# Another order of loads, splits and products while cross attention's pipeline fills

## What was changed

Key and query weights are loaded by separate transfers, the keys first, and three quarters have buffers of their own. The first pair is normalised, transposed and split into high and low parts straight from the PSUM banks. Weight quarters are split a turn ahead, and `low_parts(1)` runs in the step that held only `low_parts(0)`. Four of the eight product pairs are made in steps 2 and 3; the others, and the transposes of groups 2 and 3, come in steps 4 to 10, ahead of full turns. The first eight full turns are unrolled and have a `before` each; projections and products wait for their own quarter alone.

```diff
-        raw_qk = [staging[:, n * HALF:(n + 1) * HALF] for n in range(2)]
-        raw_vo = [sb(f"raw_vo{n}", [P, QH * CDIM + QH * HID]) for n in range(2)]
+        S0, S1 = (staging[:, n * HALF:(n + 1) * HALF] for n in range(2))
+        R0, R1 = (sb(f"raw{n}", [P, HALF])[:] for n in range(2))
+        raw_qk = [S0, S1, R1, S0]
+        raw_vo = [R0, S1, R1, S0]
...
-            before(3)
-            with eng.Fori(0, UNITS // (2 * QUADS) - 1) as m:
+            for u in range(2 * QUADS):
+                before(u + 3)
+                body(u, u)
+            with eng.Fori(0, UNITS // (2 * QUADS) - 2) as m:
...
         @block.sync
...
+            load_k(0)
             sp.dma_start(ctx_all[:, 0:NP, :], c_view[:, 0:NP, :]).then_inc(ctx_in[0], 16)
-            load_qk(0)
+            load_q(0)
+            load_k(1)
+            load_q(1)
...
+            load_k(2)
+            load_q(2)
             load_vo(0)
...
         @block.gpsimd
...
             def before(step):
-                low_parts(step)
                 if step == 0:
+                    low_parts(0)
+                    pool.wait_ge(ctx_in[0], 16)
                     pool.wait_ge(consts_set, CONSTS)
+                    keep_ctx(0, 0)
+                    low_parts(1)
+                if step == 1:
                     pool.wait_ge(xT_kept, KH)
                     pool.wait_ge(ctx_kept, 1)
-                    split_pair(0, 0)
...
+                    split_pair(1, 1)
+                    low_parts(2)
+                if step == 2:
+                    pool.wait_ge(ctx_in[1], 16)
+                    low_parts(3)
...
         @block.tensor
...
+            def turn_first():
+                pe.wait_ge(xn_s, 1)
+                for kk, bank in enumerate((bank6, bank1)):
+                    last = pe.transpose(pc(bank, 0), xn[:, 0, kk * P:(kk + 1) * P], ident)
+                last.then_inc(first_xT, 1)
+                pe.wait_ge(ctx_in[0], 16)
+                pe.transpose(pc(bank5, 0), ctx_all[:, 0, :], ident).then_inc(first_ctxT, 1)
...
             def before(step):
                 if step == 0:
-                    turn_ctx(0)
-                    turn_x(0)
+                    turn_first()
+                    turn_x(0, 0, bank6)
+                    turn_x(0, 1, bank1)
+                    turn_ctx(0, bank5)
+                    pe.wait_ge(first_low, KH + 1)
...
                 if step == 2:
+                    pe.wait_ge(xT_kept, 2 * KH)
+                    products(0, 0, bank6)
+                    products(0, 1, bank1)
+                    pe.wait_ge(ctx_kept, 2)
+                    products(1, 0, bank5)
+                if step == 3:
+                    pe.wait_ge(product_low, 3)
+                    products(1, 1, bank5)
+                if step == 4:
+                    pe.wait_ge(product_low, 4)
+                    products(2, 0, bank5)
+                    pe.wait_ge(S["shares_turned_s"], done(1))
+                    products(2, 1, bank6)
+                if step == 5:
+                    pe.wait_ge(product_low, 6)
+                    products(3, 0, bank5)
+                    pe.wait_ge(S["shares_turned_s"], done(2))
+                    products(3, 1, bank6)
+                if step == 6:
+                    pe.wait_ge(product_low, 8)
+                    turn_x(2, 0, bank5)
+                if step == 7:
+                    pe.wait_ge(xT_kept, 2 * KH + 1)
+                    turn_x(2, 1, bank5)
+                    pe.wait_ge(S["shares_turned_s"], done(4))
+                    turn_ctx(2, bank6)
...
+            def bank6_free(n):
+                if isinstance(n, int) and n in (0, 2, 3):
+                    pe.wait_ge(product_low, 2 * n + 2)
+                if isinstance(n, int) and n == 5:
+                    pe.wait_ge(ctx_kept, 3)
...
         @block.scalar
...
+            def high_of_first():
+                act.wait_ge(first_xT, 1)
+                for kk, bank in enumerate((bank6, bank1)):
+                    act.copy(x_high[0][:, kk, :], pc(bank, 0)).then_inc(first_high, 1)
...
                 if step == 2:
-                    high_parts(2)
-                    keep_ctxT(2)
-                    keep_xT(2)
+                    k_high_part(3)
+                    q_high_part(3)
+                    product_high_part(0, 0, bank6)
+                    product_high_part(0, 1, bank1)
                     product_high_part(1, 0, bank5)
...
         @block.vector
...
+            def low_of_first():
+                for kk, bank in enumerate((bank6, bank1)):
+                    dve.wait_ge(first_high, kk + 1)
+                    dve.tensor_tensor(x_low[0][:, kk, :], pc(bank, 0), x_high[0][:, kk, :], ALU.subtract).then_inc(first_low, 1)
...
```

More of the change, by code:

```diff
@@ L1396, in cross_block @@
         ctx_in = [sem(f"ctx_in{n}") for n in range(2)]
-        qk_in = [sem(f"qk_in{n}") for n in range(2)]
-        vo_in = [sem(f"vo_in{n}") for n in range(2)]
+        k_in = [sem(f"k_in{n}") for n in range(QUADS)]
+        q_in = [sem(f"q_in{n}") for n in range(QUADS)]
+        vo_in = [sem(f"vo_in{n}") for n in range(QUADS)]
+        first_high, first_low, first_xT, first_ctxT = (sem(n) for n in "first_high first_low first_xT first_ctxT".split())
         gains_in, gains_done = sem("gains_in"), sem("gains_done")
@@ L1401, in cross_block @@
             sem(n) for n in "ln_stats ln_moments ln_log ln_rstd xn_s xT_x xT_kept ctx_x ctx_kept".split())
-        qk_high, Wk_low_s, qk_low, product_x, product_high, product_low = (
-            sem(n) for n in "qk_high Wk_low_s qk_low product_x product_high product_low".split())
+        k_high, q_high, k_low, q_low, product_x, product_high, product_low = (
+            sem(n) for n in "k_high q_high k_low q_low product_x product_high product_low".split())
         block = ctx.enter_context(nc.Block())
@@ L1446, in _, with load_k, load_q @@
         def _(sp):
-            def load_qk(quad):
-                sp.dma_start(raw_qk[quad % 2], ins["xWkq"][quad]).then_inc(qk_in[quad % 2], 16)
+            def load_k(quad):
+                sp.dma_start(raw_qk[quad][:, 0:G], ins["xWkq"][quad, :, 0:G]).then_inc(k_in[quad], 16)
+            def load_q(quad):
+                sp.dma_start(raw_qk[quad][:, G:HALF], ins["xWkq"][quad, :, G:HALF]).then_inc(q_in[quad], 16)
             def load_vo(quad):
-                sp.dma_start(raw_vo[quad % 2][:], ins["xWvo"][quad]).then_inc(vo_in[quad % 2], 16)
+                sp.dma_start(raw_vo[quad], ins["xWvo"][quad]).then_inc(vo_in[quad], 16)
+            load_k(0)
             sp.dma_start(ctx_all[:, 0:NP, :], c_view[:, 0:NP, :]).then_inc(ctx_in[0], 16)
-            load_qk(0)
+            load_q(0)
+            load_k(1)
+            load_q(1)
             sp.dma_start(gq_gk[:], ins["gq_gk"]).then_inc(gains_in, 16)
-            load_qk(1)
             sp.dma_start(ctx_all[:, NP:PAIRS, :], c_view[:, NP:PAIRS, :]).then_inc(ctx_in[1], 16)
+            load_k(2)
+            load_q(2)
             load_vo(0)
-            load_vo(1)
[L1460 to L1464, removed]
+            sp.wait_ge(k_low, 1)
+            sp.wait_ge(q_low, 2)
+            load_k(3)
+            load_q(3)
+            sp.wait_ge(k_low, 2)
+            sp.wait_ge(q_low, 4)
+            load_vo(1)
+            sp.wait_ge(k_low, 3)
+            sp.wait_ge(q_low, 6)
             load_vo(2)
-            sp.wait_ge(product_x, 4)
+            sp.wait_ge(k_low, 4)
+            sp.wait_ge(q_low, 8)
             load_vo(3)
-            sp.wait_ge(qk_low, QUADS)
-            sp.wait_ge(xT_x, GROUPS)
+            sp.wait_ge(product_x, 2 * QUADS)
+            sp.wait_ge(xT_x, KH * GROUPS)
             for dst, src in prefetch:
@@ L1475, in _ @@
             pool.memset(eps[:], EPS).then_inc(consts_set, 1)
+            pool.sem_inc(pair_in, 2)
             def split_pair(pair, buf):
@@ L1482, in split_pair @@
                 pool.tensor_copy(ctx_whole[buf][:], ctxT[:, cols]).then_inc(high_in, 1)
-                pool.wait_ge(high_in, 4 * pair + 4)
+                pool.wait_ge(high_in, 4 * pair)
                 pool.tensor_tensor(x_low[buf][:], x_whole[buf][:], x_high[buf][:], ALU.subtract).then_inc(pair_in, 1)
@@ L1491, in body @@
                 ahead = u + 3
-                if ahead % QUADS == 0 and (not isinstance(b, int) or (b + 3) // QUADS + 1 < PAIRS):
+                if ahead % QUADS == 0 and live > 1 and (not isinstance(b, int) or (b + 3) // QUADS + 1 < PAIRS):
                     pair, buf = (b + 3) // QUADS + 1, (ahead // QUADS + 1) % 2
@@ L1504, in body, with k_low_part, q_low_part @@
                         pool.tensor_copy(stats_all[:, b // QUADS, :], stats[buf_of(u)][:]).then_inc(pair_kept, 1)
-            def low_parts(quad):
[L1507 to L1513, removed]
+            def k_low_part(quad):
+                pool.wait_ge(k_high, quad + 1)
+                pool.tensor_tensor(Wk_low[:, quad, :], raw_qk[quad][:, 0:G], Wk_high[:, quad, :], ALU.subtract).then_inc(k_low, 1)
```

(202 more changed lines are left out.)

20 lines of the change are left out of this document (1 added, 19 removed).

## What the kernel has to compute

```python
def _L0_xattn_ref(hidden_states, encoder_hidden_states, Wq, Wk, Wv, Wo, gq, gk):
    ...
    q = (hidden_states @ Wq).reshape(B, Sq, H, D)
    k = (encoder_hidden_states @ Wk).reshape(B, Skv, H, D)
    v = (encoder_hidden_states @ Wv).reshape(B, Skv, H, D)
    q = rmsnorm(q, gq)
    k = rmsnorm(k, gk)
    scores = jnp.einsum('bqhd,bkhd->bhqk', q, k) * scale
    attn = jax.nn.softmax(scores, axis=-1)
    out = jnp.einsum('bhqk,bkhd->bqhd', attn, v)
    out = out.reshape(B, Sq, H * D)
    return out @ Wo
...
x = x + _L0_xattn_ref(_layernorm(x, axis=-1), ctx_1024, ...)
```

## Baseline

| | |
|---|---|
| median of 3 runs | 1675.52 us (1671.47 to 1676.33) |
| the profiled execution's own time | 1672.37 us |
| its span in the trace | 1670.6 us |
| TensorE (PE) matmuls busy | 1570.3 us, 94% |
| VectorE (DVE) busy | 1374.0 us, 82% |
| ScalarE (ACT) busy | 1224.0 us, 73% |
| GpSimd (POOL) busy | 717.4 us, 43% |

### Its profile

One profiled execution on the slowest core, in us unless ns is written; L12 is line 12 of the kernel. 1 busy time (PEld: TensorE's weight loads), 2 busy tenths in 40 slices (PEclk: granted clock), 3 DMA queues, 4 the chain that ended last, 5 costly groups with the idle time before them and its releaser, 6 DMA issues. The chain is left out here.

```text
span 1670.6 us, 39531 instructions
## 1 busy us (share of the span) xinstructions
PE 1570.3 (94%) x13863; PEld 1286.6 (77%) x13867; DVE 1374.0 (82%) x2430; ACT 1224.0 (73%) x3993; POOL 717.4 (43%) x1083
## 2 busy tenths in 40 slices
PE   5889999999999999999999998479999999998898
PEld 3668888878888878888888887358888888886787
DVE  4769999989999999999999998367777767775776
ACT  2669999989999989999999998266666666664210
POOL 3246666666666666666666665230101111000210
PEclk8899999999999999999999999599999999999899
DMA  3001111111111101111111100330000000000000
GB/s 145 33 26 39 48 48 48 33 47 48 35 44 48 48 32 48 48 48 42 38 48 48 48 32 17 121 108 2 0 0 0 0 0 0 0 1 1 10 16 26
DMA packets 18076, 59.32 MB, mean 36 GB/s; under 512 B 2152, under 2 KB 8432, under 8 KB 17776
## 3 DMA queue, kind: packets, MB, share of 16 engines
q1 hardware_dynamic: 18032, 58.76, 10.6%
HBM read 56.66 MB, written 2.10 MB: 35 GB/s over the span
## 5 line engine op out<-in xcount | busy, mean ns | idle before, releaser
L500 PE MATMUL bank<-x_high,w_high 128*128 (+1 forms) x512 | 227.8, 445 | 11.5 <-POOL w_low L345 11.2
L500 PE MATMUL bank<-x_high,w_low 128*128 (+1 forms) x512 | 203.6, 398 | 0.0
L500 PE MATMUL bank<-x_low,w_high 128*128 (+1 forms) x512 | 202.6, 396 | 0.0
L345 POOL TENSOR_TENSOR w_low<-head_weights,w_high 128x1024 fp32r<-128x1024 f32 x64 | 153.5, 2398 | 5.1
L355 POOL CAST o_high<-o_chan 128x512 fp32r<-128x512 f32 x64 | 39.1, 612 | 243.8 <-DVE o_chan L901 243.8
L867 DVE SCALAR_TENSOR_TENSOR k_chan<-bank,head_weights,k_chan 128x504 f32<-128x504 f32 (+2 forms) x192 | 140.0, 729 | 4.0 <-ACT k_chan L696 1.6
L867 DVE SCALAR_TENSOR_TENSOR w_chan<-bank,head_weights,w_chan 128x504 f32<-128x504 f32 (+2 forms) x192 | 139.3, 725 | 4.0 <-ACT w_chan L696 4.0
L867 DVE SCALAR_TENSOR_TENSOR q_chan<-bank,head_weights,q_chan 128x504 f32<-128x504 f32 (+2 forms) x192 | 139.4, 726 | 1.3 <-ACT q_chan L696 1.3
L867 DVE SCALAR_TENSOR_TENSOR v_chan<-bank,head_weights,v_chan 128x504 f32<-128x504 f32 (+2 forms) x192 | 138.4, 721 | 0.1
L500 PEld LDWEIGHTS bank<-x_high,w_high 128*128 128x128 f32 x512 | 98.2, 192 | 27.0 <-issue 13.5
L1776 ACT CAST x_pc_high<-x_bank 128x256 fp32r<-128x256 f32 x64 | 23.9, 373 | 126.0 <-PE x_bank L1657 126.0
(11 more groups left out here) (246 smaller groups left out, 5359.8 us busy)
## 6 DMA issues: line engine op xcount, KB each, us to landing
head_weights<-in_w_heads SPq DMA_DIRECT2D x64, 648.5 KB, 3.9
experts<-in_xWkq SPq DMA_DIRECT2D x4, 768.0 KB, 5.7
x_raw_vo<-in_xWvo SPq DMA_DIRECT2D x4, 768.0 KB, 7.8
x_all<-in_x SPq DMA_DIRECT2D x4, 512.0 KB, 8.7
Wo<-in_Wo SPq DMA_DIRECT2D x1, 2048.0 KB, 11.5
experts<-in_experts SPq DMA_DIRECT2D x1, 2048.0 KB
out<-x_all SPq DMA_DIRECT2D x16, 128.0 KB, 1.7
ctx_all<-in_ctx SPq DMA_DIRECT2D x1, 768.0 KB, 8.5
```

The lines of the kernel that those rows point to most:

```text
L345: pool.tensor_tensor(w_low[par][:], hw[par][:, 0:W_F2], w_high[par][:], ALU.subtract).then_inc(S["w_low_s"], 1)
L500: last = pe.matmul(bank[:], weights[par][:, cols], inputs[:, turn, kk, :], start=(kk + i == 0), stop=(kk == KH - 1 and i == 2))
```

## Timing with the edit

Faster: a run takes 0.87% less time than it did.

| | before | after |
|---|---|---|
| median of 8 runs | 1675.83 us (1671.47 to 1677.64) | 1661.76 us (1659.26 to 1667.75) |
| the profiled execution's own time | 1672.37 us | 1662.78 us |
| its span | 1670.6 us | 1660.6 us |
| PE, DVE, ACT, POOL busy | 1570.3, 1374.0, 1224.0, 717.4 us | 1567.5, 1372.3, 1227.7, 714.8 us |

The ratio of the times is 0.9913, with a 95% interval of 0.9900 to 0.9927: 14.1 us less by the medians. The four engines are busy as long as before, to 4 us, so waiting went, not work.

A forecast was written before the change was run, and what follows sets the result against it. The prediction took the filling of cross attention's pipeline as the bound: 12.3 us from the filling plus 4 us from an earlier start make 16, less 3 us of new stalls, 13 us net, so 1662 us, range 1655 to 1669.

The forecast's parts named there:

- The excess in the filling: Cross attention, first projection to second full turn: 21.0 us of copy and split waits and TensorE work between turns; 12.3 can go.
- work that moves: Sixteen products (3.8 us) and three groups of transposes (4.9 us) moved into full turns, not hidden there: 8.7 us stay.
- The first projection was to start 4 us sooner: Start of cross attention: GpSimd's split of the first pair leaves the path and keys load first, estimated at 4 us.
- New stalls: Early full turns: copies, subtractions and normalisations ahead of ScalarE's and VectorE's own work take back about 3 us.
- The sum of 13 us: Whole kernel: 12.3 us from the filling and 4 us from the earlier start make 16, less 3 us of new stalls.
- The warning that inserts ahead of each engine's own work would stretch eight turns by 3 us each: Early full turns: stretched turns and a held-down clock end 8 us slower, about 1683 us; chance of slower by over 0.3%: 0.04.

## Afterwards

### Why the prediction was right, and where its terms were off

The forecast was 1662 us in a range of 1655 to 1669; the median is 1661.76. The direction, the place and the size held. Term by term, in the profiled executions:

- The excess in the filling was put at 21.0 us (47.5 us from unit 0's projection to unit 4's, less four full turns of 6.62 us), and all of it was to go but for 8.7 us of work that moves and that TensorE has to do anyway. 14.5 us of it went: the changed kernel takes 32.9 us, with TensorE idle for 4.7 instead of 11.9 us. In the six turns behind, 4.3 us came back as moved products and transposes, since TensorE has no slack in a full turn. Net 10.2 us, where 12.3 were forecast. That these are close is in part luck. The sum put TensorE's own work in the stretch at 26.5 + 8.7 = 35.2 us, and the trace of the kernel before has it busy for 35.6, but two errors cancel. Between the turns stood about 14 us of products and transposes by the timeline, since the sum counted the sixteen products that move and not the sixteen that stay in the filling; and the turns themselves took some 21.5 us and not 26.5, since the first three do not have all stages live.
- The first projection was to start 4 us sooner. It did by 4.7 us, 7.8 instead of 12.5 us behind cross attention's first instruction. With that part alone undone the projection came 6.6 us later, but only 4.2 us were left at unit 4 and 1.0 at the end; that run's ratio to the kernel before was 0.9919 against 0.9913, which does not tell it from nothing. The step took a start on one engine for a gain at the end; units 1 and 2 took 2.4 us of it back.
- New stalls, from work put ahead of the early full turns on ScalarE and VectorE, were put at 3 us. They took 3.8 us in these six turns, and all at one place: TensorE waited 2.31 us for VectorE's normalisation of two pairs, placed in the same step as the transposes that read it, and a further 1.5 us went to a granted clock of 0.87 over the next 10 us. With that normalisation one turn earlier the six turns took 3.9 us less, and the kernel 1658.3 us, 0.9882 of before.

The sum of 13 us thus stands beside 11.9 us in the traces (10.2 + 4.7 − 3.8, and 0.8 behind these turns) and 14.1 us by the medians. The warning that inserts ahead of each engine's own work would stretch eight turns by 3 us each did not come about: the first full turns, which hold the most, ran at little more than TensorE's own work (8.34 us, where 6.62 plus 1.64 of products make 8.26), and VectorE and ScalarE kept up but for that one wait.

What the prediction lacked is which of its parts the gain hangs on. **The main cause is that the weights are split a turn ahead, so that GpSimd's low parts no longer hold up the filling turns.** With the weights split late again and all else kept, the kernel took 1673.1 us, 0.9972 of before instead of 0.9913: about 10 of the 14 us, clear of the noise. Unit 0 to unit 4 took 45.2 instead of 32.9 us; TensorE waited 9.8 us for GpSimd in the turns of units 1 to 3 and ran at a mean granted clock of 0.78 instead of 0.88. The early splits cost nothing later: the six turns behind took 47.9 us with them and without.

Moving the products and groups matters in the same stretch, but little in the time. With them put back ahead of the turns and the early splits kept, unit 0 to unit 4 took 45.4 us, but 8.0 of the 12.5 us came back in the full turns. That kernel took 1665.5 us, 0.9927 of before, so that it has most of the gain without the move, and its interval overlaps that of the changed kernel: the move is worth 2 us by the ratios and 3.9 by the traces, which is not told from nothing.

In the stretch itself the two parts need each other. Before the change each filling turn had two gates: the low parts of the weights, and the copies and low parts of products and transposes on ScalarE and VectorE. The kernel before, with both late, took 47.5 us there. Either part alone shortens this by some 2 us, little more than the 1.3 us by which two executions of the same code differed, and both together by 14.5.

What stays open: the worth of the earlier start and that of the moved work; what the early splits give without the earlier start, since no kernel with that start alone was run; and what separates the traces from the medians, 2 us for the changed kernel and 4 us for the one with the work put back (8.0 us less than before by the traces, 12.1 by the medians), which the spread of 6 to 8 us between executions covers.

### What to carry to other kernels

- A wait in a profile is put down to what came last. Look for what came second to last. Here it ended 0.5 to 4.0 us earlier, and taking away one of the two shortened a stretch of 47.5 us by 2 us, taking away both by 14.5. Then count what comes back elsewhere: in the time of the kernel one of the two parts was worth 10 us, the other 2 to 4.
- Work moved into turns that keep TensorE busy throughout cost its full length there (1.64 us of products made a turn of 6.62 us take 8.34); count it against the stretch it left. Work taken a turn earlier on engines with room, as the splits here, cost nothing that a later stretch showed.
- A read placed in the same turn as its producer on another engine waits when that engine runs behind, and the clock can add to it (2.31 us of wait here, and 1.5 us of lower clock behind it; in another execution none). One turn of distance took both away.

### What the runs showed of the hardware

VectorE's normalisation of four pairs (128x256 each) took 1.38 us when GpSimd was idle (in the first row below but for its last 0.15 us) and up to 4.50 us beside GpSimd's subtractions. Timelines of the kernel before, then of the one with the products and groups put back:

```profile
1071.99 1.38 DVE L1827 TENSOR_SCALAR experts<-x_all,moments,rstd 128x256 f32<-128x256 f32 x4 [2.17 <-ACT rstd L1695]
...
1086.71 3.90 DVE L1827 TENSOR_SCALAR experts<-x_all,moments,rstd 128x256 f32<-128x256 f32 x4
...
1098.32 4.50 DVE L1827 TENSOR_SCALAR experts<-x_all,moments,rstd 128x256 f32<-128x256 f32 x4
```

```profile
1084.19 3.83 DVE L1898 TENSOR_SCALAR experts<-x_all,moments,rstd 128x256 f32<-128x256 f32 x4
...
1099.86 1.38 DVE L1898 TENSOR_SCALAR experts<-x_all,moments,rstd 128x256 f32<-128x256 f32 x4 [1.26 <-PE x_bank L1581]
```

GpSimd's low parts ran from 1086.06 to 1089.81 and from 1098.53 to 1102.34 in the first kernel, and in the second from 1083.67 to 1087.56 but not about 1100. The subtractions nearly kept their length: in the first kernel those of a quarter's query weights took 2.35 us at 1087.46, beside a normalisation, and 2.35 us at 1074.65, where none ran; in the second, in two halves, 2.64 and 2.50 us. In the changed kernel groups 2 and 3 are normalised in full turns, at 0.73 us for two pairs. What this gave of the gain was not measured by itself. The Trainium skill's page "SBUF — State Buffer", section "Who interferes with whom", says that VectorE and GpSimd share a pair of ports, that a tensor_scalar can enter a mode that takes it, and that whichever comes second is blocked until the other instruction ends. The trace agrees: the normalisation of 3.90 us began 0.65 us into the first of GpSimd's two subtractions and ended at 1090.61, 0.80 us behind the second. No run here shows the mode itself.

TensorE's clock dropped behind a short wait: behind 2.31 us without a matmul the projections' matmuls took 0.63 instead of 0.40 us up to 1152.4 us, the lower of the two levels (1.2 against 2.4 GHz), and 0.40 us again in the next turn. In the run with the first pair put back the same wait, also 2.31 us long, was followed by a granted clock of 1.00 and a turn of 7.02 instead of 8.58 us: the same wait does not always bring the lower clock. From that run's timeline:

```profile
1151.35 0.63 PE L1582 MATMUL x_bank<-cst,experts 128*128 128x128 f32 x4 [2.31 <-DVE experts L1913]
1151.73 0.48 PE L1654 MATMUL x_bank<-Wk_high,x_ctx_high 128*128 128x512 f32 x1
...
1158.75 0.48 PE L1654 MATMUL x_bank<-Wk_high,x_ctx_high 128*128 128x512 f32 x1
```
